# A transformer block: layer norm statistics from ScalarE accumulators, centring and scaling on GpSimd

### What does this kernel compute?

```python
def _layernorm(x, axis=-1, eps=1e-05):
    m = jnp.mean(x, axis=axis, keepdims=True)
    v = jnp.var(x, axis=axis, keepdims=True)
    return (x - m) / jnp.sqrt(v + eps)
...
    h = h + _L0_attn_ref(_layernorm(h, axis=-1), ...)      # 8 heads, top 26 of 198 scores
    h = h + _L0_ffn_ref(_layernorm(h, axis=-1), ...)       # 16 experts, top 24 tokens each
```

### What does the change do?

The two statistics functions of VectorE are gone. ScalarE copies `Hs` and `H1` out of PSUM in four pieces instead of one, and each piece accumulates its row sums. GpSimd multiplies the sums by -1/128 and adds them to the rows (`centre`), which gives the centred rows in `xn` or `xn2`. ScalarE squares these rows with an accumulated sum, and takes logarithm and exponential of it; GpSimd makes the Newton step and multiplies the rows in place by the result (`refine`). ScalarE's four passes that made `xn` and `xn2` from `Hs` and `H1` are gone. The second norm's `inv_std` moves from slot 18 to 20 on ScalarE, its `refine` from 19 to 21 on GpSimd; the first norm's from 10 to 12 and 11 to 13. Four slots of the `hotS` products on GpSimd move (15, 16, 18, 20, 22, 24 become 16, 17, 18, 22, 23, 24).

```diff
@@ -63,7 +63,7 @@
     UNITS = [(0, 1, 2)] + [(t, t + 1) for t in range(3, T, 2)]
-    HOT_SLOTS = (15, 16, 18, 20, 22, 24)
+    HOT_SLOTS = (16, 17, 18, 22, 23, 24)
     EV_LAG = 4
@@ -114,9 +114,8 @@
         VP = sb2("VP", [LC, R, H, 2 * E])
-        stats = sb("stats", [LC, R, 6])
-        mv = sb("mv", [LC, R, 2])
         rstd = sb("rstd", [LC, 5, R])
+        squares = sb("squares", [LC, R, D])
...
@@ -479,31 +478,32 @@
-            def refine(mvt, r, exped, done, n):
-                var = mvt[:, :, 1]
-                settle(pool, 2 * n + 2)
+            def per_row(v):
+                return v.rearrange("p (r a) -> p r a", a=1).broadcast_to([LC, R, D])
+            def centre(src, x, r, step, n):
+                pool.tensor_scalar(r[:, 1, :], r[:, 0, :], -1.0 / D, None, ALU.mult).then_inc(step, 1)
+                pool.wait_ge(step, 2 * n + 1)
+                pool.tensor_tensor(x[:, :, :], src[:, :, :], per_row(r[:, 1, :]), ALU.add).then_inc(step, 1)
+            def refine(x, r, exped, done, made, n):
                 pool.wait_ge(exped, 2 * n + 2)
-                pool.tensor_tensor(r[:, 4, :], r[:, 1, :], r[:, 1, :], ALU.mult).then_inc(done, 1)
-                pool.tensor_scalar(r[:, 0, :], var, EPS, -0.5, ALU.add, ALU.mult).then_inc(done, 1)
-                pool.wait_ge(done, 7 * n + 2)
-                pool.tensor_tensor(r[:, 4, :], r[:, 4, :], r[:, 0, :], ALU.mult).then_inc(done, 1)
-                settle(pool, 7 * n + 3)
-                pool.wait_ge(done, 7 * n + 3)
-                pool.tensor_scalar(r[:, 4, :], r[:, 4, :], 1.5, None, ALU.add).then_inc(done, 1)
-                pool.wait_ge(done, 7 * n + 4)
-                pool.tensor_tensor(r[:, 2, :], r[:, 4, :], r[:, 1, :], ALU.mult).then_inc(done, 1)
-                pool.wait_ge(done, 7 * n + 5)
-                pool.tensor_tensor(r[:, 3, :], mvt[:, :, 0], r[:, 2, :], ALU.mult).then_inc(done, 1)
-                settle(pool, 7 * n + 6)
-                pool.wait_ge(done, 7 * n + 6)
-                pool.tensor_scalar(r[:, 3, :], r[:, 3, :], -1.0, None, ALU.mult).then_inc(done, 1)
+                pool.tensor_tensor(r[:, 3, :], r[:, 1, :], r[:, 1, :], ALU.mult).then_inc(done, 1)
+                pool.tensor_scalar(r[:, 4, :], r[:, 2, :], -0.5 / D, -0.5 * EPS, ALU.mult, ALU.add).then_inc(done, 1)
+                pool.wait_ge(done, 5 * n + 2)
+                pool.tensor_tensor(r[:, 3, :], r[:, 3, :], r[:, 4, :], ALU.mult).then_inc(done, 1)
+                pool.wait_ge(done, 5 * n + 3)
+                pool.tensor_scalar(r[:, 3, :], r[:, 3, :], 1.5, None, ALU.add).then_inc(done, 1)
+                pool.wait_ge(done, 5 * n + 4)
+                pool.tensor_tensor(r[:, 4, :], r[:, 3, :], r[:, 1, :], ALU.mult).then_inc(done, 1)
+                pool.wait_ge(done, 5 * n + 5)
+                pool.tensor_tensor(x[:, :, :], x[:, :, :], per_row(r[:, 4, :]), ALU.mult).then_inc(made, 1)
                 for t in range(T):
-                    if t == 11 and s.runs(0):
-                        refine(mv, rstd, var_exp, newton, s.group(0))
                     if t == 19 and s.runs(0):
@@ -537,7 +537,14 @@
                     if t == 19 and s.runs(2):
-                        refine(mv2, rstd2, var2_exp, newton2, s.group(2))
+                        g = s.group(2)
+                        pool.wait_ge(h1_copied, g + 1)
+                        pool.wait_ge(xg_done, past(G * (g - 1)))
+                        centre(H1[s.parity(2)], xn2[s.parity(2)], rstd2, centred2, g)
+                    if t == 21 and s.runs(2):
+                        refine(xn2[s.parity(2)], rstd2, var2_exp, newton2, xn2_made, s.group(2))
+                    if t == 13 and s.runs(0):
+                        refine(xn, rstd, var_exp, newton, xn_made, s.group(0))
                     if t == 4 and s.runs(3):
@@ -556,6 +563,11 @@
                                            .broadcast_to([G * NX, NX, CAP]), ALU.mult).then_inc(spread_made, 1)
+                    if t == 11 and s.runs(0):
+                        g = s.group(0)
+                        pool.wait_ge(h_copied, g + 1)
+                        pool.wait_ge(xnT_done, past(g))
+                        centre(Hs, xn, rstd, centred, g)
                     late = t in (0, 2)
@@ -639,24 +651,8 @@
-            def layer_stats(src, ready, st, mvt, step, refined, n):
-                dve.wait_ge(ready, n + 1)
-                dve.wait_ge(refined, past(7 * n))
-                for r in range(R):
-                    dve.bn_stats(st[:, r, :], src[:, r, :]).then_inc(step, 1)
-            def layer_moments(st, mvt, step, n):
-                settle(dve, 2 * R * n + R)
-                dve.wait_ge(step, 2 * R * n + R)
-                for r in range(R):
-                    dve.bn_aggr(mvt[:, r, :], st[:, r, :]).then_inc(step, 1)
             def between(s, t):
-                if t == 10 and s.runs(0):
-                    layer_moments(stats, mv, stat_step, s.group(0))
-                if t == 18 and s.runs(2):
-                    layer_moments(stats2, mv2, stat2_step, s.group(2))
                 if t == 2 and s.runs(3):
@@ -688,10 +684,6 @@
-                if t == 9 and s.runs(0):
-                    layer_stats(Hs, h_copied, stats, mv, stat_step, newton, s.group(0))
-                if t == 17 and s.runs(2):
-                    layer_stats(H1[s.parity(2)], h1_copied, stats2, mv2, stat2_step, newton2, s.group(2))
                 if t == 1 and s.runs(3):
@@ -761,11 +753,14 @@
-            def inv_std(mvt, r, step, exped, refined, n):
-                act.wait_ge(step, past(2 * R * n + 2 * R))
-                act.wait_ge(refined, past(7 * n))
-                act.activation(r[:, 0, :], mvt[:, :, 1], ACT.Ln, bias=eps_col[:, 0:1]).then_inc(exped, 1)
+            def inv_std(x, r, step, squared, exped, n):
+                act.wait_ge(step, 2 * n + 2)
+                for j in range(R):
+                    ins = act.activation(squares[:, j, :], x[:, j, :], ACT.Square, accum_out=r[:, 2, j:j + 1])
+                ins.then_inc(squared, 1)
+                act.wait_ge(squared, n + 1)
+                act.activation(r[:, 0, :], r[:, 2, :], ACT.Ln, bias=eps_col[:, 0:1], scale=1.0 / D).then_inc(exped, 1)
                 act.wait_ge(exped, 2 * n + 1)
@@ -804,8 +799,10 @@
                     act.wait_ge(hr_copied, past(16 * g))
-                    act.activation(Hs[:, :, :], pA[0:LC, 0:R * D].rearrange("p (r d) -> p r d", r=R), ACT.Copy) \
-                       .then_inc(h_copied, 1)
+                    for r in range(R):
+                        ins = act.activation(Hs[:, r, :], pA[0:LC, r * D:r * D + D], ACT.Copy,
+                                             accum_out=rstd[:, 0, r:r + 1])
+                    ins.then_inc(h_copied, 1)
                 if t == 10 and s.runs(2):
@@ -813,16 +810,8 @@
                        .then_inc(ri_copied, 1)
-                if t == 10 and s.runs(0):
-                    inv_std(mv, rstd, stat_step, var_exp, newton, s.group(0))
                 if t == 12 and s.runs(0):
-                    g = s.group(0)
-                    act.wait_ge(newton, 7 * g + 7)
-                    act.wait_ge(xnT_done, past(g))
-                    for r in range(R):
-                        act.activation(xn[:, r, :], Hs[:, r, :], ACT.Identity,
-                                       bias=rstd[:, 3, r:r + 1], scale=rstd[:, 2, r:r + 1]).then_inc(xn_made, 1)
+                    inv_std(xn, rstd, centred, squared, var_exp, s.group(0))
                 if t == 12 and s.runs(3):
@@ -894,8 +883,10 @@
                     act.wait_ge(y_done, past(g - 1))
-                    act.activation(H1[p][:, :, :], pO[0:LC, 0:R * D].rearrange("p (r d) -> p r d", r=R), ACT.Copy) \
-                       .then_inc(h1_copied, 1)
+                    for r in range(R):
+                        ins = act.activation(H1[p][:, r, :], pO[0:LC, r * D:r * D + D], ACT.Copy,
+                                             accum_out=rstd2[:, 0, r:r + 1])
+                    ins.then_inc(h1_copied, 1)
                 if t == 0 and s.runs(4):
@@ -906,8 +897,8 @@
                     act.preload_act_table_set(EXP_LN_TABLES)
-                if t == 18 and s.runs(2):
-                    inv_std(mv2, rstd2, stat2_step, var2_exp, newton2, s.group(2))
+                if t == 20 and s.runs(2):
+                    inv_std(xn2[s.parity(2)], rstd2, centred2, squared2, var2_exp, s.group(2))
                 if t in (5, 7) and s.runs(4):
@@ -915,13 +906,6 @@
                                    ACT.Copy).then_inc(xe_copied, 1)
-                if t == 20 and s.runs(2):
-                    p, g = s.parity(2), s.group(2)
-                    act.wait_ge(newton2, 7 * g + 7)
-                    act.wait_ge(xg_done, past(G * (g - 1)))
-                    for r in range(R):
-                        act.activation(xn2[p][:, r, :], H1[p][:, r, :], ACT.Identity,
```

(13 more changed lines are left out.)

### What does the profiler show before the change?

The page is one execution under the profiler, slowest core; times in us unless marked ns, Lnnn a source line. Parts: engine busy times, 40 slices in busy tenths (PEclk is TensorE's granted clock), DMA queues, the critical chain, the costliest instruction groups (busy, mean ns, idle before and its releaser), DMA issues. The chain is left out here.

```text
span 2295.8 us, 59765 instructions
## 1 busy us (share of the span) xinstructions
PE 1940.0 (85%) x13675; PEld 1584.7 (69%) x13675; DVE 2114.3 (92%) x10733; ACT 1560.5 (68%) x5484; POOL 958.8 (42%) x1731
## 2 busy tenths in 40 slices
PE   2567888988898889988888989888889888888888
PEld 2456667777777667777766777777767777776677
DVE  2699999999999999999999999999999999999920
ACT  1355777777777776777777777777777777777642
POOL 2123444344444444444444344444444444444331
PEclk9677889999979998999999898989998999999765
DMA  7633244443324444433344443324444433340000
GB/s 117 82 43 45 38 60 61 54 56 50 46 38 60 60 60 50 55 45 45 48 60 61 55 55 45 52 36 60 60 60 50 59 43 44 46 61 12 5 5 8
DMA packets 153133, 114.32 MB, mean 50 GB/s; under 512 B 13691, under 2 KB 148457, under 8 KB 152777
## 3 DMA queue, kind: packets, MB, share of 16 engines
q1 hardware_dynamic: 152776, 110.50, 36.2%
HBM read 90.98 MB, written 6.49 MB: 42 GB/s over the span
## 5 line engine op out<-in xcount | busy, mean ns | idle before, releaser
L640 DVE MATCH_REPLACE8 left<-top,left 128x198 f32<-128x198 f32 x2400 | 816.4, 347 | 2.2 <-issue 1.9
L577 POOL TENSOR_TENSOR prob<-left,ex 128x198 f32<-128x198 f32 x800 | 476.8, 609 | 636.7 <-DVE left L640 494.1
L627 DVE MAX8 top<-left 128x8 f32<-128x198 f32 x2400 | 740.8, 350 | 2.0 <-issue 1.1
L1263 PE MATMUL pT<-ident,prob 128*99 128x128 f32 x1600 | 365.3, 314 | 99.7 <-POOL prob L577 78.3
L965 ACT ACTIVATE ex<-pS,nmax 128x198 f32<-128x198 f32 x800 | 296.0, 423 | 179.7 <-DVE left L640 159.7
L1263 PEld LDWEIGHTS pT<-ident,prob 128*99 128x99 f32 x1600 | 238.5, 182 | 217.2 <-POOL prob L577 127.3
L958 ACT ACTIVATE nmax<-top 128x1 f32<-128x1 f32 x800 | 147.1, 199 | 296.6 <-DVE top L627 276.9
L568 POOL TENSOR_SCALAR hotS<-tok_iota,slotv 96x198 f32<-96x198 f32 x256 | 265.6, 1038 | 122.9 <-issue 98.2
L1075 PE MATMUL pA<-tokWT,X 126*99 126x128 f32 (+1 forms) x1280 | 285.3, 354 | 3.3 <-issue 3.3
L627 DVE MAX8 top<-pS 128x8 f32<-128x198 f32 x800 | 249.3, 354 | 35.6 <-issue 34.0
L973 ACT ACTIVATE extop<-top,nmax 128x26 f32<-128x26 f32 x800 | 252.9, 316 | 39.2 <-ACT extop L973 0.7
(11 more groups left out here) (160 smaller groups left out, 3313.5 us busy)
## 6 DMA issues: line engine op xcount, KB each, us to landing
X<-in_x_dram SPq DMA_DIRECT2D x192, 150.1 KB
X<-in_x_dram SPq DMA_DIRECT2D x192, 149.3 KB
X<-in_x_dram SPq DMA_DIRECT2D x192, 148.5 KB
QM<-QT SPq DMA_DIRECT2D x256, 24.8 KB, 1.9
HR<-Hs SPq DMA_DIRECT2D x32, 198.0 KB
out_dram<-Y SPq DMA_DIRECT2D x32, 198.0 KB
PT<-in_L_tok_W_dram SPq DMA_DIRECT2D x1, 294.0 KB, 2.9
PT<-in_L_ffn_b_dram SPq DMA_DIRECT2D x6, 8.0 KB
```

The lines of the kernel that those rows point to most:

```text
L577: pool.tensor_tensor(prob[:, q.buf, :], left[:, q.buf, :], ex[:, q.buf, :], ALU.mult) \
L627: dve.max(top[:, q.buf, 8 * r:8 * r + 8], src).then_inc(top_found[r], 1)
L640: dve.match_replace(left[:, q.buf, :], what, src, TAKEN).then_inc(taken[r], 1)
L1263: ins = pe.transpose(pT[m.bank][0:LC, at:at + 128], prob[:, m.buf, LC * c:LC * c + LC], ident[:, :])
```

### What were the times without the change?

| | |
|---|---|
| time, median of 3 runs (lowest to highest) | 2298.49 us (2292.16 to 2300.42) |
| profiled execution: time, span | 2297.61 us, 2295.8 us |
| PE busy | 1940.0 us (85%) |
| VectorE (DVE) busy | 2114.3 us (92%) |
| ScalarE (ACT) busy | 1560.5 us (68%) |
| GpSimd (POOL) busy | 958.8 us (42%) |
| granted TensorE clock, mean | 0.887 |

### Did it help?

New time over old: 1.0252, so slower.

The changed kernel took 2355.01 us (median; 2346.84 to 2356.03), the kernel before in the same job 2295.32 us: a ratio of 1.0252, 95% interval 1.0231 to 1.0272. The change made it slower by about 60 us.

The account below looks back on a forecast made before the run. VectorE was taken to bound the middle of the kernel. From 2298.5 us, 77.7 us of statistics leave and 61 us of stalls are added, giving 2282 us, between 2222 and 2328 us.

Parts of the forecast that it names:

- VectorE sets the time in the middle: Middle of the kernel: VectorE busy 298.74 of 300 us, so whatever leaves it shortens the time unless something new makes it wait.
- The gain of 77.7 us: VectorE's statistics leaving: 27.6 + 27.3 us of BATCH_NORM_STATS2 and 22.8 us of BATCH_NORM_AGGREGATE, 2.4 us per group.
- The idle time of 28.3 us: VectorE idle ahead of the statistics, taken to lie mostly in pipeline filling and draining, where another wait replaces it; no gain.
- The stall of 1.9 us per group: End of each group: some 2 us more work where ScalarE is behind, GpSimd waiting for squares; 61 us in all.
- its bad case: The stall at each group's end is 3.3 us, 106 us in all, ending at 2326 us; slower by over 0.5% had 0.31.
- small operations and the scaling pass: GpSimd at the end of a group, after waiting for the squares: about 3 us before the next prob.
- the five buffers: VectorE reuses its five buffers only after prob and the accumulated exponentials, so late prob was to stall it.
- added work on ScalarE: Squares replace the xn passes, two copies split in four, 512 accumulator reads cost 192 ns each, 98 us in all.
- 1.3 us had been estimated: Each of GpSimd's 128 added passes over 99x512, estimated from 1022 ns for 128x396; 170 us in all.

### Why was the prediction wrong?

The forecast was 2282 us with a range of 2222 to 2328 us; measured were 2355.01 us. It put a gain on VectorE against a stall near the end of each group, and found the gain larger.

**The main cause of the measured outcome** is the second norm's new work, which leaves TensorE without work for 2.21 us near the end of a group, and the TensorE clock that is lost behind that wait. GpSimd waits for ScalarE's squares and root (6.59 us in the group looked at) ahead of the next attention product `prob` in its list; TensorE waits for that product; the granted clock then falls from 1.00 to 0.50, and TensorE needs 14.82 us for a list of work that takes 9.25 us at the full clock. The scores of the next group's first tiles then come late, and VectorE, which sets the time, stalls 1.23 and 1.44 us. With nothing added but five products without use that filled this wait, the changed kernel took 2260.08 us instead of 2355.01 us, with the attention product coming as late as before; the same products in the kernel before changed its time by 0.3% only. In a group of the changed kernel where the clock came back sooner behind the same wait of 2.21 us, VectorE stalled 0.22 us. With the second norm alone changed the kernel took 2366.31 us, with the first alone 2259.24 us.

The Trainium skill says of the clock (TensorE: Matmul & The Clock Gate, section "Part 1: The HAM clock gate") that "the default state is throttled, and activity releases the throttle", with the two levels 1.2 and 2.4 GHz. The trace agrees on the two levels: 0.50 behind the wait and 1.00 throughout where the wait was filled; 1.00 came back after over 12 us of work without a gap in one group, and within 4 us in another.

**VectorE sets the time in the middle, so work taken from it is time gained: right.** The kernel with the first norm alone changed shows it: 36 us less, for 34 us of VectorE time taken away (next point).

**The gain of 77.7 us: somewhat too large.** The forecast added the mean durations of the statistics, but instructions on VectorE overlap. In the timeline of the kernel before, four BATCH_NORM_STATS2 delay the next MAX8 by 0.78 us and four BATCH_NORM_AGGREGATE the next instruction by 0.27 us:

```profile
1245.85 0.86 DVE L646 BATCH_NORM_STATS2 stats<-H 99x6 f32<-99x128 f32 x4
1246.63 0.61 DVE L627 MAX8 top<-left 128x8 f32<-128x198 f32 x2
1247.16 0.36 DVE L652 BATCH_NORM_AGGREGATE mv<-stats 99x2 f32<-99x6 f32 x4
1247.43 0.06 DVE L640 MATCH_VALUE_LOAD left<-top,left 128x8 f32 x1
```

That is 1.05 us for a norm, 34 us for 32 groups, and 67 us for both.

**The idle time of 28.3 us ahead of the statistics counted as nothing: right.** It was two single waits, and longer waits took their place. At the start of the run 10.6 us ahead of the statistics and 26.3 us ahead of the first scores became 41.7 us ahead of the scores; at its end 17.7 us and 15.2 us (ahead of the routing) became 37.3 us.

**The stall of 1.9 us per group, from the crowded end of a group: the step that failed.** From the reciprocal that VectorE makes once in a group (22 intervals from 542.5 to 1998.8 us before, 21 from 550.4 to 1977.4 us after) a group takes 66.20 us before and 67.95 us after. With 2.1 us less work by the timeline, 1.75 us more time means that the new stalls cost 3.85 us: twice what was forecast, where 3.3 us was its bad case. 32 x 1.75 us = 56 us is nearly all of the loss. The windows from 200 to 2000 us, before and after, show the idle time by itself (the third busy time is VectorE's):

```profile
200.00:2000.00 1800.00, 1580.14 (x11510) 1296.39 (x11511) 1784.90 (x9109) 1310.44 (x4636) 800.80 (x1436) 0.92 0.39 52
200.00:2000.00 1800.00, 1600.83 (x11260) 1337.71 (x11258) 1701.84 (x8462) 1294.17 (x5095) 872.08 (x1445) 0.87 0.39 51
```

VectorE was idle for 15.10 us of them before and for 98.16 us after, that is for 0.6 and 3.7 us of a group, 3.1 us more; the rest of the 3.85 us is VectorE's busy time, which fell by 1.4 us and not by 2.1 us.

**Its mechanism was only half right.** That GpSimd would hold up prob behind its wait for the squares was foreseen; its small operations and the scaling pass behind that wait, put at about 3 us, took 2.43 us. But the delay was to reach VectorE through the five buffers that VectorE can reuse only after prob, and that wait is 10.8 us in the whole run. It came through TensorE, of which the forecast said nothing: neither its order nor its clock was priced. The forecast also blamed added work on ScalarE; but ScalarE's busy time rose only from 1560.5 to 1581.8 us, since what it lost nearly paid for the squares and accumulator reads. The order of ScalarE's list did have a part: the squares began 5.81 us after the centred rows were ready. Whether squares placed earlier would shorten GpSimd's wait was not tested.

**Open:** a third stall, 0.82 us ahead of tile 19 of the 25, is in the changed kernel and (1.02 us) in the one with the filled wait. There TensorE had waited 2.97 us for ScalarE's one-hot rows, which now stand behind four copies of `H1` in place of one. The kernel before waits there too (2.43 us), and VectorE does not stall. The cause of this stall was not tested. It matters: with the wait filled, VectorE's waits ahead of the scores for which the profile names no releaser sum to 25.1 us, with the first norm alone changed to 2.6 us, and the two kernels take the same time, 2260.08 and 2259.24 us. So even with the clock kept up behind the wait, the second norm's half gained nothing. Nor was it tested why the two halves don't add up.

### What carries over to other kernels?

Work taken from the bounding engine is worth the distance that it puts between its neighbours in the timeline, not the sum of its durations. Where the new home of the work makes an engine wait in the middle of its list, follow what stands behind that wait to TensorE, and ask whether TensorE goes idle there: a gap of 2.2 us cost 5.6 us of TensorE time behind it in the group looked at, because the clock fell. A few products without use in such a gap tell in one run whether the clock is the cause; moving the waiting step later in the list helps only as far as no other wait takes its place.

### What was not expected of the hardware?

A single wait of 2.21 us, in 4 us with TensorE busy for 1.79 us, was followed by more than 12 us of full work at half the clock; behind an equal wait in another group the clock was back within 4 us. A GpSimd product of 99x512 by a row scalar (broadcast operand) took 1039 ns, hardly more than the 1022 ns of a product of two full 128x396 operands, where 1.3 us had been estimated. A ScalarE square of 99x128 and its accumulator read took 305 and 196 ns by their records, but four such pairs ran within 1.30 us (1207.97 to 1209.27 us in the changed kernel's timeline), 0.33 us each.
